# Transposing the attention quotients into their own bank, with the convolution copied out by ScalarE

## The chip, the cores and the metric

The kernel runs on one core of a Trainium2 chip. The metric is the device time of one launch in microseconds (us); lower is better. A core has TensorE (PE, with weight loads listed apart as PEld), VectorE (DVE), ScalarE (ACT), GpSimd (POOL), and SyncE (SP), which issues the plain DMAs. Each engine works through its own program in order and waits on semaphores for the others.

## The reference

One pre-norm transformer layer on 16 sequences of 512 tokens, width 128, float32:

```python
x = x + attention(layernorm(x))
x = x + moe(layernorm(x))
# attention: 8 heads of 16, rope on q and k, linear form
num = q @ (k^T v) * scale + sum(v);  den = q . sum(k) * scale + 512
o = (num / den + depthwise_conv5(v, w, b)) * (h @ Wg.T);  out = o @ Wo.T
# moe: softmax gate over 8 experts, top 2; silu(y @ w1[e] + b1[e]) @ w2[e] + b2[e], weighted and summed
```

## The kernel before

The program has two stages. The first (0 to about 309 us) does attention and routing, one sequence (a "batch" of 512 tokens) after another; the second multiplies tiles of 512 routed rows with the weights of one expert each and adds the two results of every token. The change lies in the first stage.

The first stage is a software pipeline written out by hand. Every engine has a function `step(i, par)`, called for i = -2 to 20, and `on(i, lag)` says whether the work that lags the newest batch by `lag` steps exists. So step i projects batch i, does the attention of batch c = i-1, adds the residual of batch i-2, gates (softmax and top 2) batch i-3 and sends batch f = i-4 to its experts. What stands in a `step` is the order on that engine; a semaphore wait holds everything behind it there.

The names that matter:

- TensorE: `qp` (two banks) holds the projections of q (L454, L455) and later in the same step the numerators and denominators of the batch before (L487 to L491, done: `num_psum`). `kvp` holds k and v (L504 to L506). `CV` (shown as conv) holds the convolution, 15 products (L422 to L424, called from L539). `XB` (rows) holds in turn the rank counts, transposed rows, the gate's logits (L511) and transposed rows again. `GW` (gate_wo) holds the output projection `wo` (L474) and then the gate projection.
- VectorE, head of a step: `kvbd` (L932), `q_c` and `q_s` (L941, L943), `nb` (L949, the scale and shift of both layernorms, needs `rs`), `place` (L895 to L899: `rk`, `tmp`, `slot_f`, `slots`, the row numbers to which batch f goes), `xres` (L955, residual), `rden` and `att` (L960, L965: the quotients num / den).
- VectorE, middle of a step: `k_c` and `k_s` (L981, L986), `shift_logits` (L851, L853), `oT` (L993), `choose` (softmax and top 2, from L861, with layernorm statistics between), which ends with `ve`, the variances (L823). In the first four steps it then splits expert weights (L903), after ScalarE has made the high halves (L617).
- GpSimd: `qrot` (L736), four indirect DMAs that scatter batch f to its first experts (L727; they wait for `slots`), `ktok` (L742, needs `k_s`), four more scatters, then `rs` (L749, a power, needs `ve`).

In this kernel the quotients are transposed by a product with the identity that adds them onto the convolution in its own bank:

```python
for j in range(SUB):
    last = nc.tensor.matmul(CV[:, j * P:(j + 1) * P], att[:, j, :], idn, start=False, stop=True,
                            skip_group_check=True)
```

`oT` then reads `CV`, adds the bias and multiplies by the gate, and the next convolution waits for it (`o_ready`).

Of the kernel before, what the change touches and what calls it, by code (L numbers as in the profile page):

```python
# [6 lines left out]
ALU = mybir.AluOpType  # L7
# [65 lines left out]
def build(nc, x, first, second, tables_k, table, w_experts, b_experts, out):  # L73
# [5 lines left out]
    with ExitStack() as ctx:  # L79
# [127 lines left out]
        rden = sa("rden", [P, SUB, H])  # L207
        att = sa("att", [P, SUB, D])
        oT = sa("oT", [P, S])
        yT = sa("yT", [P, S])  # L210
# [21 lines left out]
        def b_part(block, at, n):  # L232
# [11 lines left out]
            q_psum qp_psum q_sin q_rot kvp_psum k_sin ktok_ready vtok_ready conv_psum g_psum g_saved  # L244
            kv_psum vs_psum v_row v_low v_ends ks_masked num_psum rden_ready att_ready a_tr o_ready
            wo_psum x2_ready yn_ready w_kept y_tr yT_ready gate_psum lgs_ready
# [167 lines left out]
        def _(pe):  # L414
# [21 lines left out]
            def step(i, par):  # L436
# [12 lines left out]
                if on(i, 0):  # L449
                    after(pe, "xnTl_ready", b + 1)  # L450
                    after(pe, "att_ready", b - 1)
                    if i == 0:
                        pe.wait_ge(s["wsplit"], 2)
                    project(qp[:, 0:512], 0, par, "q_psum")  # L454
                    project(qp[:, 512:1024], 1, par, "qp_psum")  # L455
# [43 lines left out]
                if on(i, 0):  # L499
                    after(pe, "v_low", b)  # L500
                    for j in range(SUB):
                        rows = slice(PAD + j * P, PAD + (j + 1) * P)
                        dst = kvp[:, 2 * j * D:2 * (j + 1) * D]
                        nc.tensor.matmul(dst, xnT_h[par][:, rows], wproj_h[:, 3:5, :], start=True, stop=False)  # L504
                        nc.tensor.matmul(dst, xnT_h[par][:, rows], wproj_l[:, 3:5, :], start=False, stop=False)
                        last = nc.tensor.matmul(dst, xnT_l[par][:, rows], wproj_h[:, 3:5, :], start=False, stop=True)  # L506
                    last.then_inc(s["kvp_psum"], 1)
                if on(i, 3):
                    after(pe, "yT_ready", i - 2)
# [3 lines left out]
                    last.then_inc(s["gate_psum"], 1)  # L513
                if on(i, 1):

                    after(pe, "att_ready", c + 1)
                    for j in range(SUB):
                        last = nc.tensor.matmul(CV[:, j * P:(j + 1) * P], att[:, j, :], idn, start=False, stop=True,
                                                skip_group_check=True)
                    last.then_inc(s["a_tr"], 1)  # L520
                if on(i, -1):
# [9 lines left out]
                if on(i, 0):  # L531

                    after(pe, "o_ready", b)
                    if i == 0:
# [75 lines left out]
        def _(act):  # L610
# [15 lines left out]
            def step(i, par):  # L626
                b, c, e, o = i, i - 1, i - 3, 1 - par
                if on(i, 1):
                    after(act, "vs_psum", c + 1)
                    after(act, "num_psum", c)  # L630
                    nc.scalar.copy(vrow_h[0:1, 0:D], kvp[0:1, 0:D]).then_inc(s["v_row"], 1)
# [147 lines left out]
        def _(dve):  # L779
# [109 lines left out]

            def place(b, par):  # L890

                link = chain(b * RT_STEPS + 18)
                after(dve, "rank_psum", b + 1)
                ranks = XB[:, 0:SUB * E].rearrange("p (j e) -> p j e", j=SUB)
                nc.vector.tensor_tensor(rk[:], ranks, reg0, ALU.add).then_inc(s["rk_read"], 1)  # L895
                after(dve, "rk_read", b + 1)
                link(nc.vector.tensor_tensor(tmp16[:], oh[:], rk[:].unsqueeze(1).to_broadcast([P, TOP_K, SUB, E]), ALU.mult))
# [25 lines left out]
            def step(i, par):  # L923
# [27 lines left out]
                if on(i, 4):  # L951
                    place(i - 4, par)
                if on(i, 2):
                    after(dve, "wo_psum", d + 1)
                    nc.vector.tensor_tensor(batch(xres, d), GW[:].rearrange("p (j d) -> p j d", j=SUB), batch(xres, d),  # L955
                                            ALU.add).then_inc(s["x2_ready"], 1)
                if on(i, 1):
                    after(dve, "num_psum", c + 1)
# [15 lines left out]
                if hurry and has_ln(i):  # L974
                    variances(i, par)
                if on(i, 0):

                    after(dve, "kvp_psum", b + 1)
                    after(dve, "ktok_ready", b)
                    k = kvp[:].rearrange("p (j c) -> p j c", j=SUB)[:, :, 0:D]  # L980
                    nc.vector.tensor_tensor(k_c[:], k, tabk[:, 0], ALU.mult)  # L981

                    def halves(v, t):
# [3 lines left out]
                    last_k.then_inc(s["k_sin"], 1)  # L987
                if on(i, 3):
                    shift_logits(i - 3)
                if on(i, 1):  # L990
                    after(dve, "a_tr", c + 1)
                    after(dve, "wo_psum", c)
                    nc.vector.scalar_tensor_tensor(oT[:], CV[:], lb, gT[o][:], ALU.add,  # L993
                                                   ALU.mult).then_inc(s["o_ready"], 1)
                if on(i, 3):
# [176 lines left out]
```

## Time and profile before

| | |
|---|---|
| three timed runs | 599.57 us median (598.02 to 600.34) |
| the profiled execution | 602.37 us, of which the span of its instructions is 600.6 |
| TensorE busy in the span (matmul) | 511.1 us, 85% |
| VectorE busy | 462.8 us, 77% |
| GpSimd busy | 374.1 us, 62% |
| ScalarE busy | 297.4 us, 50% |
| mean granted TensorE clock | 0.925 of 2.4 GHz |

A busy time is a sum over the whole span. The "chain that ended last" starts from the last instruction and goes back, at each step to what released it or to the instruction before it on its engine; only work on that chain sets the time.

### The profile page before, as it was taken

The page shows a single profiled execution, that of the slowest core. Times are in us where ns is not written, and L with a number is a line of the kernel's source. Part 1 is how long each engine was busy: PE and PEld are TensorE (multiplying, and loading weights), DVE is VectorE, ACT ScalarE, POOL GpSimd, SP SyncE. Part 2 cuts the span into 40 slices and gives each one's busy share as a digit, 9 for nine tenths or more (in the row PEclk, how much of TensorE's full clock was granted, in tenths as well). Part 3 has the DMA queues.
Part 4 walks back from the last instruction along what each step waited for, and adds up shares of the span by engine and source line. Part 5 has one row for each costly group of instructions (what it writes and reads, how often), then busy time and mean ns, then how long its engine had stood idle before and what let it go on. Part 6 is the DMA issues. An engine that isn't in the chain of part 4 may idle for free.

```text
span 600.6 us, 10649 instructions
## 1 busy us (share of the span) xinstructions
PE 511.1 (85%) x2913; PEld 417.3 (69%) x2913; DVE 462.8 (77%) x1410; ACT 297.4 (50%) x658; POOL 374.1 (62%) x318
## 2 busy tenths in 40 slices
PE   2899899999999999983308999999999999999950
PEld 2787678777778777863207888878788877887730
DVE  6688889889979888866526878878788888887840
ACT  2435333344334333321204777677777776776640
POOL 3334367777776777677740000388878788888875
PEclk9999899999989998985557999999999999999985
DMA  8527878868886811111176676798999999999853
GB/s 296 150 70 207 313 254 301 299 214 284 286 284 244 287 50 39 34 39 42 56 277 214 233 265 233 261 290 272 285 286 315 303 304 302 314 298 293 237 146 66
DMA packets 66827, 134.23 MB, mean 224 GB/s; under 512 B 8144, under 2 KB 26704, under 8 KB 61648
## 3 DMA queue, kind: packets, MB, share of 16 engines
q1 hardware_dynamic: 51408, 116.23, 54.5%
q0 software_dynamic: 15360, 17.32, 13.2%
q8 instruction: 24, 0.39, 0.3%
q14 instruction: 35, 0.29, 0.2%
HBM read 29.83 MB, written 62.54 MB: 154 GB/s over the span
## 4 chain that ended last, share of the span: by engine, by line
PE 44%; POOL 22%; DVE 11%; issue 11%; DMA 6%; ACT 3%; POOLq 1%; SPq 1%; DVEq 0%; ACTq 0%
POOL rows_in L727 12%; POOL xres L768 4%; PE rows L417 4%; DMA wst<-wres 4%; PE qp L422 3%; PE qp L424 3%; PE qp L423 3%; PE kvp L422 3%; POOL rs L749 3%; PE kvp L423 3%; PE kvp L424 3%; PE conv L422 3%; PE conv L424 2%; PE conv L423 2%; POOL got L764 2%
## 5 line engine op out<-in xcount | busy, mean ns | idle before, releaser
L727 POOL DMA_INDIRECT rows_in<-yrow,slots x128 | 124.3, 971 | 54.3 <-issue 32.2
L764 POOL DMA_INDIRECT got<-rows_out,slots x64 | 66.3, 1036 | 94.5 <-issue 93.0
L768 POOL DMA_INDIRECT xres<-rows_out,slots x64 | 105.6, 1650 | 19.5 <-issue 19.2
L1081 DVE TENSOR_TENSOR hl<-hf,hh 128x512 fp32r<-128x512 f32 x156 | 108.8, 698 | 5.4
L697 ACT ACTIVATE hf<-qp,wst 128x512 f32<-128x512 f32 x104 | 72.1, 694 | 43.0 <-PE qp L424 38.3
L1079 DVE CAST hh<-hf 128x512 fp32r<-128x512 f32 x156 | 70.6, 452 | 25.9 <-ACT hf L697 24.8
L622 ACT ACTIVATE yrow<-xres,nb,rs 128x128 f32<-128x128 f32 x64 | 26.4, 482 | 71.6 <-DVE nb L949 71.6
L422 PE MATMUL qp<-xT_h,wst 128*128 128x512 f32 x104 | 45.5, 438 | 2.8 <-DVE xT_l L1049 1.6
L749 POOL TENSOR_TENSOR rs<-ve,half 128x8 f32<-128x8 f32 x20 | 36.0, 1801 | 18.2 <-DVE ve L823 17.7
L697 ACT ACTIVATE hf<-kvp,wst 128x512 f32<-128x512 f32 x52 | 36.0, 693 | 21.7 <-PE kvp L424 20.0
L683 ACT ACTIVATE yo<-gate_wo,wv 128x128 f32<-128x128 f32 x156 | 44.3, 373 | 0.8 <-PE gate_wo L417 0.7
L424 PE MATMUL qp<-xT_l,wst 128*128 128x512 f32 x104 | 41.5, 399 | 0.0
L423 PE MATMUL qp<-xT_h,wst 128*128 128x512 f32 x104 | 41.3, 397 | 0.0
L676 ACT CAST xT_h<-rows 128x512 fp32r<-128x512 f32 x39 | 22.9, 587 | 29.9 <-PE rows L417 28.7
L1049 DVE TENSOR_TENSOR xT_l<-rows,xT_h 128x512 fp32r<-128x512 f32 x39 | 26.6, 682 | 13.2 <-ACT xT_h L676 13.2
L417 PE MATMUL rows<-first_sb,xg 128*128 128x128 f32 x156 | 24.3, 280 | 13.6 <-DMA xg<-rows_in 13.6
L422 PE MATMUL conv<-xnT_h,wconv_h 128*128 128x512 f32 x80 | 32.3, 404 | 2.6 <-DVE oT L993 2.5
L622 ACT ACTIVATE xn<-xres,nb,rs 128x128 f32<-128x128 f32 x64 | 26.4, 485 | 16.1 <-DVE nb L949 16.1
L417 PEld LDWEIGHTS rows<-first_sb,xg 128*128 128x128 f32 x156 | 20.0, 144 | 18.9 <-issue 13.9
L423 PE MATMUL conv<-xnT_h,wconv_l 128*128 128x512 f32 x80 | 31.6, 396 | 0.0
L424 PE MATMUL conv<-xnT_l,wconv_h 128*128 128x512 f32 x80 | 31.6, 395 | 0.0
L736 POOL TENSOR_TENSOR qrot<-q_c,q_s 128x512 f32<-128x512 f32 x16 | 20.2, 1265 | 17.9 <-DVE q_s L943 17.9
(188 smaller groups left out, 1433.1 us busy)
## 6 DMA issues: line engine op xcount, KB each, us to landing
wst<-wres SPq DMA_DIRECT2D x39, 1030.5 KB, 5.2
rows_out<-tail SPq DMA_DIRECT2D x28, 1280.0 KB
xg<-rows_in SPq DMA_DIRECT2D x39, 272.0 KB, 3.6
rows_out<-yo SPq DMA_DIRECT2D x39, 256.0 KB, 3.3
wraw<-in_w_experts SPq DMA_DIRECT2D x8, 512.0 KB, 4.4
out_x<-xres SPq DMA_DIRECT2D x16, 256.0 KB, 3.6
rows_in<-tail SPq DMA_DIRECT2D x9, 272.0 KB, 2.1
rows_in<-yrow,slots POOLq DMA_INDIRECT x128, 4.8
```

The lines of the kernel that those rows point to most:

```text
L417: last = nc.tensor.transpose(dst[:, j * P:(j + 1) * P], src(j), idn)
L422: nc.tensor.matmul(dst, w_h, r_h, start=first, stop=False)
L423: nc.tensor.matmul(dst, w_l, r_h, start=False, stop=False)
L424: third = nc.tensor.matmul(dst, w_h, r_l, start=False, stop=last)
L622: last = nc.scalar.activation(dst[:, j, 0:D], xres[:, x_batch * SUB + j, :], ACT.Identity, bias=nb[o][:, at + j:at + j + 1], scale=rs[o][: ...
L697: nc.scalar.activation(hf[c][:], hbank(t, c), ACT.Silu, bias=b_part(wst[t % NBUF], c, 1)).then_inc(s["h_silu"], 1)
L727: nc.gpsimd.indirect_dma_start(rows_in, bass.IndirectOffsetOnAxis(ap=slots[:, f, k, j:j + 1], axis=0), rows_of(f)[:, j, :], None).then_inc ...
L749: nc.gpsimd.tensor_tensor(rs[par][:], ve[:], half[:], ALU.pow).then_inc(s["ln_rs"], 1)
L764: nc.gpsimd.indirect_dma_start(got[b % N_GOT][:, j, :], None, rows_out, bass.IndirectOffsetOnAxis(ap=slots[:, b, 1, j:j + 1], axis=0)).the ...
L768: nc.gpsimd.indirect_dma_start(xres[:, b * SUB + j, :], None, rows_out, bass.IndirectOffsetOnAxis(ap=slots[:, b, 0, j:j + 1], axis=0), com ...
L1079: nc.vector.tensor_copy(hh[c][:], hf[c][:]).then_inc(s["h_high"], 1)
L1081: nc.vector.tensor_tensor(hl[c][:], hf[c][:], hh[c][:].bitcast(F32), ALU.subtract).then_inc(s["h_low"], 1)
```

## The change

Four things are altered. TensorE transposes the quotients with its transpose operation into the first bank of `qp`, ahead of the gate's logits and no longer onto the convolution. ScalarE copies the convolution with its bias to `convb`, at the start of a step, and the next convolution waits for that copy (`cv_saved`). VectorE adds the two (`sumT`) and multiplies by the gate (`oT`), two instructions in place of one, ahead of `shift_logits` and `k_s`. And `place` is cut in two: reading the ranks (`regions`) stays, the rest follows the residual. The projection of q now waits for `o_sum` where it waited for `att_ready`.

```diff
@@ TensorE, projection of q
-                    after(pe, "att_ready", b - 1)
+                    after(pe, "o_sum", b - 1)
@@ TensorE, after the product for kvp
+                if on(i, 1):
+                    after(pe, "att_ready", c + 1)
+                    transposes(qp[:, 0:512], lambda j: att[:, j, :], "a_tr")
                 if on(i, 3):
                     after(pe, "yT_ready", i - 2)
...
-                if on(i, 1):
-
-                    after(pe, "att_ready", c + 1)
-                    for j in range(SUB):
-                        last = nc.tensor.matmul(CV[:, j * P:(j + 1) * P], att[:, j, :], idn, start=False, stop=True,
-                                                skip_group_check=True)
-                    last.then_inc(s["a_tr"], 1)
@@ TensorE, convolution
-                    after(pe, "o_ready", b)
+                    after(pe, "cv_saved", b)
@@ ScalarE, first thing in a step
+                if on(i, 1):
+                    after(act, "conv_psum", c + 1)
+                    after(act, "o_sum", c)
+                    nc.scalar.activation(convb[:], CV[:], ACT.Identity, bias=lb).then_inc(s["cv_saved"], 1)
@@ VectorE
-            def place(b, par):
-
-                link = chain(b * RT_STEPS + 18)
+            def regions(b):
+
                 after(dve, "rank_psum", b + 1)
                 ranks = XB[:, 0:SUB * E].rearrange("p (j e) -> p j e", j=SUB)
                 nc.vector.tensor_tensor(rk[:], ranks, reg0, ALU.add).then_inc(s["rk_read"], 1)
+
+            def place(b):
+
+                link = chain(b * RT_STEPS + 18)
                 after(dve, "rk_read", b + 1)
...
                 if on(i, 4):
-                    place(i - 4, par)
+                    regions(i - 4)
                 if on(i, 2):
                     after(dve, "wo_psum", d + 1)
                     nc.vector.tensor_tensor(batch(xres, d), GW[:].rearrange("p (j d) -> p j d", j=SUB), batch(xres, d),
                                             ALU.add).then_inc(s["x2_ready"], 1)
+                if on(i, 4):
+                    place(i - 4)
...
                     nc.vector.tensor_tensor(k_c[:], k, tabk[:, 0], ALU.mult)
+                if on(i, 1):
+                    after(dve, "a_tr", c + 1)
+                    after(dve, "cv_saved", c + 1)
+                    nc.vector.tensor_tensor(sumT[:], qp[:, 0:512], convb[:], ALU.add).then_inc(s["o_sum"], 1)
+                    after(dve, "o_sum", c + 1)
+                    after(dve, "wo_psum", c)
+                    nc.vector.tensor_tensor(oT[:], sumT[:], gT[o][:], ALU.mult).then_inc(s["o_ready"], 1)
+                if on(i, 3):
+                    shift_logits(i - 3)
+                if on(i, 0):
...
                     last_k.then_inc(s["k_sin"], 1)
-                if on(i, 3):
-                    shift_logits(i - 3)
-                if on(i, 1):
-                    after(dve, "a_tr", c + 1)
-                    after(dve, "wo_psum", c)
-                    nc.vector.scalar_tensor_tensor(oT[:], CV[:], lb, gT[o][:], ALU.add,
-                                                   ALU.mult).then_inc(s["o_ready"], 1)
```

How this stands in the built programs, in a step of the middle of the first stage. Line numbers after the change differ by 2 to 17.

VectorE, head of a step, from the layernorm scales to the quotients, before:

```order
L949 SCALAR_TENSOR_TENSOR nb<-mv,rs 128x8
L895 TENSOR_TENSOR rk<-rows,second_sb 128x32
L897 TENSOR_TENSOR tmp<-oh,rk 128x64
L898 TENSOR_REDUCE slot_f<-tmp 128x8
L899 CAST slots<-slot_f 128x8
L955 TENSOR_TENSOR xres<-gate_wo,xres 128x512
L960 RECIPROCAL rden<-qp 128x32
L965 TENSOR_TENSOR att<-qp,rden 128x256 x2
```

VectorE, the same place, after:

```order
L954 SCALAR_TENSOR_TENSOR nb<-mv,rs 128x8
L896 TENSOR_TENSOR rk<-rows,second_sb 128x32
L960 TENSOR_TENSOR xres<-gate_wo,xres 128x512
L902 TENSOR_TENSOR tmp<-oh,rk 128x64
L903 TENSOR_REDUCE slot_f<-tmp 128x8
L904 CAST slots<-slot_f 128x8
L967 RECIPROCAL rden<-qp 128x32
L972 TENSOR_TENSOR att<-qp,rden 128x256 x2
```

The residual `xres` has moved in front of `tmp`, `slot_f` and `slots`; `rden` still follows both.

VectorE, middle of a step, from the rotation of k to the start of the choice (`red<-ex`), before:

```order
L981 TENSOR_TENSOR k_c<-kvp,tabk 128x512
L986 TENSOR_TENSOR k_s<-kvp,tabk 128x32x8 x2
L851 TENSOR_REDUCE red<-lgs 128x4
L853 TENSOR_TENSOR lg<-lgs,red 128x32
L993 SCALAR_TENSOR_TENSOR oT<-conv,second_sb,gT 128x512
L861 TENSOR_REDUCE red<-ex 128x4
```

VectorE, the same place, after:

```order
L988 TENSOR_TENSOR k_c<-kvp,tabk 128x512
L992 TENSOR_TENSOR sumT<-qp,convb 128x512
L995 TENSOR_TENSOR oT<-sumT,gT 128x512
L853 TENSOR_REDUCE red<-lgs 128x4
L855 TENSOR_TENSOR lg<-lgs,red 128x32
L1003 TENSOR_TENSOR k_s<-kvp,tabk 128x32x8 x2
L863 TENSOR_REDUCE red<-ex 128x4
```

`k_s` has moved behind four instructions, two of them 512 wide, and there is one wide instruction more.

TensorE, from the last product for `kvp` to the gate projection, before:

```order
L506 MATMUL kvp<-wproj_h,xnT_l 128x256
L511 MATMUL rows<-second_sb,yT 128x8 x4
L518 MATMUL conv<-first_sb,att 128x128 x4
L417 MATMUL rows<-first_sb,xn 128x128 x4
L422 MATMUL gate_wo<-xnT_h,wproj_h 128x512
```

TensorE, the same place, after:

```order
L508 MATMUL kvp<-wproj_h,xnT_l 128x256
L419 MATMUL qp<-first_sb,att 128x128 x4
L516 MATMUL rows<-second_sb,yT 128x8 x4
L419 MATMUL rows<-first_sb,xn 128x128 x4
L424 MATMUL gate_wo<-xnT_h,wproj_h 128x512
```

The quotients' pass stands ahead of the logits and writes `qp`; the transposes of the next batch now follow the logits directly, which share their bank.

## Rows read from the trace of the kernel before

**Rows 1.** Chain that ended last, 103 to 139 us: start, length, engine, tile, line.

```profile
111.22 1.30 POOL ktok L742
...
117.47 1.69 POOL rs L749
...
121.07 0.18 DVE slots L899
...
121.29 0.74 issue
```

**Rows 2.** Timeline of GpSimd, first scatter of a batch: start, length, idle before and releaser.

```profile
90.70 1.03 POOL L727 DMA_INDIRECT rows_in<-yrow,slots  x1 [1.34 <-DVE slots L899]
...
168.98 1.03 POOL L727 DMA_INDIRECT rows_in<-yrow,slots  x1 [1.64 <-DVE slots L899]
...
186.32 1.03 POOL L727 DMA_INDIRECT rows_in<-yrow,slots  x1 [1.33 <-DVE slots L899]
...
250.38 1.03 POOL L727 DMA_INDIRECT rows_in<-yrow,slots  x1 [1.33 <-DVE slots L899]
...
277.54 0.96 POOL L727 DMA_INDIRECT rows_in<-yrow,slots  x1 [1.04 <-DVE slots L899]
```

**Rows 3.** Timeline of all engines, 118 to 122 us, head of a step.

```profile
118.06 1.14 PE L474 MATMUL gate_wo<-second_sb,oT 128*128 128x128 f32 x8
...
119.13 1.26 POOL L736 TENSOR_TENSOR qrot<-q_c,q_s 128x512 f32<-128x512 f32 x1
...
119.19 1.23 DVE L949 SCALAR_TENSOR_TENSOR nb<-mv,rs 128x8 f32<-128x8 f32 x1 [0.37 <-POOL rs L749]
...
121.15 0.68 DVE L955 TENSOR_TENSOR xres<-gate_wo,xres 128x512 f32<-128x512 f32 x1
...
121.75 0.35 DVE L960 RECIPROCAL rden<-qp 128x32 f32<-128x32 f32 x1
```

**Rows 4.** Timeline of all engines, 108 to 112 us, middle of a step.

```profile
108.67 0.69 DVE L981 TENSOR_TENSOR k_c<-kvp,tabk 128x512 f32<-128x512 f32 x1 [0.66 <-PE kvp L506]
...
109.28 1.14 PE L518 MATMUL conv<-first_sb,att 128*128 128x128 f32 x8
109.28 0.74 DVE L986 TENSOR_TENSOR k_s<-kvp,tabk 128x256 f32<-128x256 f32 x2
...
110.25 0.60 PE L417 MATMUL rows<-first_sb,xn 128*128 128x128 f32 x4
...
110.45 0.75 DVE L993 SCALAR_TENSOR_TENSOR oT<-conv,second_sb,gT 128x512 f32<-128x512 f32 x1
...
111.12 0.18 DVE L861 TENSOR_REDUCE red<-ex 128x4 f32<-128x32 f32 x1
```

**Rows 5.** Groups by line over the whole span: count, busy us, mean ns, idle before.

```profile
L1081 DVE TENSOR_TENSOR hl<-hf,hh 128x512 fp32r<-128x512 f32 x156 | 108.8, 698 | 5.4
...
L706 ACT ACTIVATE yTs<-conv,wst 128x512 f32<-128x512 f32 x13 | 8.9, 681 | 1.1 <-PE conv L424 1.1
```

**Rows 6.** Timeline of all engines, 540 to 576 us, second stage.

```profile
560.53 0.74 DVE L1081 TENSOR_TENSOR hl<-hf,hh 128x512 fp32r<-128x512 f32 x1
...
560.55 0.95 POOL L764 DMA_INDIRECT got<-rows_out,slots  x1 [0.30 <-issue]
```

**Rows 7.** Timeline of VectorE, 33 to 38 us, the weight split of a first step.

```profile
33.80 2.37 DVE L903 TENSOR_TENSOR wres<-wraw,wres 128x1024 fp32r<-128x1024 f32 x2
...
37.03 0.29 DVE L932 TENSOR_TENSOR kvbd<-kv,second_sb 128x128 f32<-128x128 f32 x1 [0.87 <-PE kv L446]
```

**Rows 8.** Timeline of all engines, 268 to 277 us, last steps of the stage.

```profile
268.74 2.05 PE L518 MATMUL conv<-first_sb,att 128*128 128x128 f32 x8
...
275.68 2.05 PE L474 MATMUL gate_wo<-second_sb,oT 128*128 128x128 f32 x8
```

**Rows 9.** Busy us by engine in one stretch, PEclk the granted clock (1.00 is 2.4 GHz).

```profile
166.00:184.00 18.00, 16.56 (x106) 13.71 (x104) 14.67 (x60) 6.12 (x17) 12.33 (x13) 0.91 0.75 261
```

**Rows 10.** Chain that ended last, 165 to 200 us, head of the step after a slow one.

```profile
183.85 1.23 DVE tmp L897
```

More of the change, by code:

```diff
@@ L208, in build @@
         att = sa("att", [P, SUB, D])
+        convb = sa("convb", [P, S])
+        sumT = sa("sumT", [P, S])
         oT = sa("oT", [P, S])
@@ L244, in build @@
             q_psum qp_psum q_sin q_rot kvp_psum k_sin ktok_ready vtok_ready conv_psum g_psum g_saved
-            kv_psum vs_psum v_row v_low v_ends ks_masked num_psum rden_ready att_ready a_tr o_ready
+            kv_psum vs_psum v_row v_low v_ends ks_masked num_psum rden_ready att_ready a_tr cv_saved o_sum o_ready
             wo_psum x2_ready yn_ready w_kept y_tr yT_ready gate_psum lgs_ready
@@ L975, in step @@
                     variances(i, par)
+                k = kvp[:].rearrange("p (j c) -> p j c", j=SUB)[:, :, 0:D]
                 if on(i, 0):
@@ L979, in step @@
                     after(dve, "ktok_ready", b)
-                    k = kvp[:].rearrange("p (j c) -> p j c", j=SUB)[:, :, 0:D]
                     nc.vector.tensor_tensor(k_c[:], k, tabk[:, 0], ALU.mult)
+                if on(i, 1):
[8 more added lines that the diff above has]
+                if on(i, 0):
                     def halves(v, t):
```

## The prediction

> **What bounds the kernel now.** I read the chain that ended last first. Between 90 and 260 us the reader is to see one loop in it: eight scatters of GpSimd with `ktok` between them, `rs`, then on VectorE `nb` and the four instructions of `place`, then 0.74 us until GpSimd's next scatter issues [rows 1]. The timeline of GpSimd confirms it: each batch's first scatter waits for `slots` [rows 2], and from 90.70 to 168.98 there are five such loops of 15.66 us. One loop, 168.98 to 186.32, takes 17.34; the four from there to 250.38 take 64.06, so three ordinary ones and one more of some 17. In the stretch of the long one the granted TensorE clock is 0.91 on average, so part of it ran at 1.2 GHz [rows 9]. TensorE is busy 85% of the span, but in this loop it is not what ends last; VectorE has 0.37 us to spare before `nb`, where it waits for `rs` [rows 3].
>
> A row to hold on to is `nb`: 1.23 us on eight columns, while `qrot` runs on GpSimd from 119.13 for 1.26 [rows 3]. After the long step it was `tmp` that took 1.23 [rows 10]. So a VectorE instruction with two inputs in SBUF stands still while GpSimd runs a two-input instruction. The Trainium skill says the same ("SBUF — State Buffer", Who interferes with whom): the two engines share a port that one of them holds for a whole instruction.
>
> **The change part by part.**
>
> *Rank pass behind the residual.* The output projection ends at 119.20, before `nb` is through [rows 3], so the residual need not wait; but it now stands between `nb` and `slots`, on the loop. It costs what it moves its successor by: 121.75 - 121.15 = 0.60 us [rows 3]. Nothing hides it: `qrot`, which could, is over when `nb` is. The step that follows `slots` on VectorE (`rden`) starts when it did.
>
> *The sum and `k_s`.* Before, `k_c` starts at 108.67, `k_s`, `red` and `lg` take from 109.28 to 110.45 (1.17), `oT` 0.67 more, and the choice starts at 111.12 [rows 4]. Now `sumT` and `oT` come after `k_c`. `sumT` reads PSUM like `k_c`, 0.61 [rows 4]; `oT` reads SBUF twice like the group of 698 ns, 0.70 [rows 5]. `k_s` so ends at 108.67 + 0.61 + 0.61 + 0.70 + 1.17 = 111.76, 1.74 later than its 110.02. GpSimd wanted it at 111.22 [rows 1], and 0.60 later now, at 111.82. With the time a semaphore takes, this is a tie; I book 0.05, bounds 0 and 0.15. The choice starts 0.64 later, about as much as the loop is later, so VectorE keeps a spare 0.3.
>
> *ScalarE's copy.* The nearest row is 681 ns [rows 5]. It comes where ScalarE waits for TensorE's next product; cost 0. If that idle time were gone, `yrow` would be later by at most 0.68.
>
> *Transposes.* The four products are 1.14 us in eight passes, four transposes 0.60 [rows 4]: TensorE is given 0.54 a step. But the next batch's transposes share a bank with the logits, and now follow them directly instead of the quotients; they wait for ScalarE to copy the logits out. I book no gain; the upper bound is the 0.54.
>
> *Convolution.* It no longer waits for `oT`; at 110.45 + 0.75 = 111.20 that ended [rows 4] just as the gate projection did, so an ordinary step gains nothing.
>
> *`oT` with two SBUF inputs.* It may meet scatters. In the second stage a gather of the same kind ran its 0.95 us beside such an instruction of 0.74, which started 0.02 ahead [rows 6]: nothing is lost.
> The Trainium skill's rule ("SBUF — State Buffer", Who interferes with whom) that two SBUF inputs on VectorE contend with a GpSimd instruction that reads SBUF would, taken to hold for scatters, add up to one `oT` a loop; the row above speaks against that.
>
> The sum, loop by loop:
> - First steps, no scatters yet: `k_s` is 1.31 later, with it everything behind it on ScalarE (the copy of v, then the high halves of the weights) and so VectorE's split. The split ended at 36.17 and `kvbd` then waited 0.87 for TensorE [rows 7]: 1.31 - 0.87 = 0.44 each for steps 1 and 2, and 0.64 in step 3, whose choice stands ahead of the split. Together 1.5 (0 to 3.3, when nothing of 1.31 is absorbed).
> - The loop that ends at 90.70: `nb` is not held in it, so `slots` was early and `k_s` will be late for GpSimd. Between the ordinary 0.65 and the whole 1.74: 0.9.
> - Eight ordinary loops by 0.60 + 0.05: 5.2 (4.8 to 6.0).
> - Two long ones. There `nb` passes ahead of `qrot`, and `tmp` is what is held [rows 10]; the residual fits under that hold, but `k_s` comes late. 0.3 together (0 to 1.3).
> - The last two, 250.38 to 277.54 [rows 2], then GpSimd runs through. `place` of batch 13 now waits for the projection that takes 2.05 at 1.2 GHz [rows 8] and for the residual, 0.60: 2.65. Ahead of it `oT` and half of the 2.05 of the quotients' pass [rows 8] leave the path to the choice, 0.67 + 1.02, less some 0.35 because the pass now delays the logits: 1.3. Net 1.3 (0.6 to 2.65).
>
> That is 9.2. In addition TensorE now waits longer in each loop (0.54 less work, 0.65 more time), and two of ten loops already began at 1.2 GHz. A loop that does costs 17.34 - 15.66 = 1.7 now; of that I take 1.2 for the changed kernel, since its ordinary loop is longer. I expect one more: 1.2. Sum 10.4.
>
> The profiled execution took 602.4 (span 600.6 and 1.8 around it), 2.8 above the median of the runs, 599.6. 602.4 + 10.4 = 612.8 for a profiled one; taken off the 2.8, **610.0**. The bounds of the terms (the first scatter loop 0.65 to 1.74) give 6.1 to 16.2 with the clock term at 0 to 1.2: 605.7 to 615.8 on the median.
>
> **The rivals.**
> 1. *TensorE sets the pace.* For it: 16.56 of 18.0 us busy in the long loop [rows 9], and the convolution is freed of a wait. Then 0.54 a step is a gain, 16 x 0.54 = 8.6: 591.0. Against it: `nb` waits for `rs`, first scatters for `slots` in all rows. It decides if TensorE's step is longer than GpSimd's loop. 0.06.
> 2. *More slow clock.* If all eight ordinary loops begin at 1.2 GHz, seven more by 1.2: 8.4, so 618.4. For it: the longer waits; against: eight of ten began at full clock with a wait in each. 0.14.
> 3. *The residual is hidden under `qrot`.* If VectorE becomes later than `rs`, by more than its spare 0.3, `nb` goes ahead of `qrot` and the residual runs while `tmp` would be held, as in rows 10. Then the ordinary loops cost nothing: 610.0 - 5.2 = 604.8. Against: VectorE and GpSimd are shifted alike by my sum. 0.12.
> 4. *`oT` holds the scatters* (the rule above; price 0.70 [rows 5], the place GpSimd's first four scatters): 11 x 0.70 = 7.7, 617.7. 0.03.
> 5. *It does nothing*: the first steps absorb everything, the loop keeps 15.66 because a wait I do not see takes the residual in. 600. 0.07.
>
> **How the numbers follow.** My forecast, 610.0 with its range of 605 to 616, has 0.58. Between 603 and 617 lie the forecast, the third rival, and most of what is between forecast and second; rivals 1 and 5 (0.13) and about half of 2 and 4 lie outside, 0.2 in all. Half a per cent, 3 us, is about what a measurement of this kernel can tell from no change. Slower by more than that: forecast, 2, 3, 4, together 0.87. Within: 0.07. Faster: 0.06.
>
> **What would show it.** Right: the distance between first scatters grows from 15.66 to about 16.3; in ordinary loops the chain shows `nb`, `rk`, `xres`, `tmp`; `nb` still takes 1.23; `ktok` starts within 0.2 of the end of the fourth scatter; GpSimd waits about 2.2 us for `slots` where it waited 1.64; the second stage is as long as before. Wrong: `nb` short and `tmp` long in most loops (rival 3); scatters above 1.0 us beside `oT` (rival 4); half-clock stretches at the head of most steps (rival 2); first scatters waiting less for `slots` than now (rival 1).

## The result and the profile after

Over ten runs each, taken on the same chips, the changed kernel took 617.28 us (614.68 to 619.31) and the kernel before 600.32 (598.02 to 606.43): a ratio of 1.0269, with a 95% interval of 1.0235 to 1.0303. The forecast was 610.0 with a range of 603 to 617: the direction was right, and the size fell short by 7, to the upper edge of the range (on the first three runs of before, 599.57, the ratio gives 615.7). Ratios here and below are not quotients of the medians, and they leave out runs in a slower state of the chip, of which among the experiments only the eighth has any (three of ten).

The profiled execution after took 614.03 us (span 612.2, mean granted clock 0.914), 11.7 more than that of before. The spans of the timed runs after are 612.9 to 617.5, so this profile is of one of the quickest executions.

The chain that ended last, 120 to 130 us: start, length, engine, tile, line.

```profile
120.36 1.69 POOL rs L751
...
122.08 1.24 DVE nb L954
123.31 0.10 DVE rk L896
123.42 0.60 DVE xres L960
124.01 0.14 DVE tmp L902
...
124.43 0.18 DVE slots L904
...
124.66 0.74 issue
125.40 1.03 POOL rows_in L729
```

It is the loop of [rows 1] with one piece more: `xres`, 0.60 us, stands between `rk` and `tmp`. `nb` is held as before (1.23 in [rows 3]).

The timeline of GpSimd, first scatters of four batches and the `ktok` between them: start, length, idle before and releaser.

```profile
107.79 1.03 POOL L729 DMA_INDIRECT rows_in<-yrow,slots  x1 [2.11 <-DVE slots L904]
114.14 1.29 POOL L744 TENSOR_TENSOR ktok<-k_c,k_s 128x512 f32<-128x512 f32 x1 [1.53 <-DVE k_s L1003]
125.40 1.03 POOL L729 DMA_INDIRECT rows_in<-yrow,slots  x1 [2.11 <-DVE slots L904]
130.31 1.29 POOL L744 TENSOR_TENSOR ktok<-k_c,k_s 128x512 f32<-128x512 f32 x1
141.58 1.03 POOL L729 DMA_INDIRECT rows_in<-yrow,slots  x1 [2.11 <-DVE slots L904]
```

These answer to [rows 2]. The wait for `slots` has grown from 1.64 in the loop at 168.98 to 2.11. But there are two kinds of loop now. That from 125.40 is 16.18 long and `ktok` waits for nothing; that from 107.79 is 17.61, and `ktok` waits 1.53 for `k_s`. Of the ten loops from 91.60 to 260.94, five are of 16.18 to 16.24 and five of 17.49 to 17.77. Before, eight of ten were of 15.65 to 15.69, and two of 17.34 and 17.04.

What tells the two kinds apart is the clock. Two stretches: their length, the busy us of PE, PEld, DVE, ACT and POOL, and behind these the granted clock (0.52 and 1.00):

```profile
107.10:110.50 3.40, 3.00 (x14) 3.00 (x15) 1.69 (x7) 2.19 (x6) 2.10 (x3) 0.52 0.95 341
125.00:141.00 16.00, 14.54 (x100) 11.91 (x100) 14.25 (x58) 6.48 (x18) 11.96 (x11) 1.00 0.56 199
```

The long loop begins with 3.4 us at 1.2 GHz, the short one has none. There are such stretches at the head of six loops that start between 91 and 261 us; before, at the head of two between 90 and 250. Here is what one does, in the timeline of all engines from 107 to 115 us:

```profile
107.50 1.12 PE L419 MATMUL rows<-first_sb,yrow 128*128 128x128 f32 x4 [1.18 <-ACT yrow L620]
...
111.05 0.69 DVE L988 TENSOR_TENSOR k_c<-kvp,tabk 128x512 f32<-128x512 f32 x1 [2.23 <-PE kvp L508]
...
111.65 0.96 POOL L729 DMA_INDIRECT rows_in<-yrow,slots  x1 [0.30 <-issue]
111.66 0.68 DVE L992 TENSOR_TENSOR sumT<-qp,convb 128x512 f32<-128x512 f32 x1
...
112.37 0.69 DVE L995 TENSOR_TENSOR oT<-sumT,gT 128x512 f32<-128x512 f32 x1
112.61 0.63 PE L419 MATMUL rows<-first_sb,xn 128*128 128x128 f32 x4 [0.36 <-ACT lgs L649]
...
113.30 0.75 DVE L1003 TENSOR_TENSOR k_s<-kvp,tabk 128x256 f32<-128x256 f32 x2
```

TensorE waits 1.18 us for `yrow`, the clock falls there, and the `kvp` products that follow run at half speed. VectorE so waits 2.23 for `k_c`, against 0.66 in [rows 4]. The length of TensorE's wait does not tell which loops these are. It is 1.11 to 1.24 in all ten. Behind the following one, from TensorE's timeline, the clock stayed up:

```profile
176.57 0.66 PE L419 MATMUL rows<-first_sb,yrow 128*128 128x128 f32 x4 [1.23 <-ACT yrow L620]
```

Before, the wait was 0.81 to 1.16 where there was one, and the two slow heads followed waits of 0.84 and 0.85. VectorE's wait of 2.23 is the same as in a long loop of before, where the timeline shows:

```profile
172.85 0.69 DVE L981 TENSOR_TENSOR k_c<-kvp,tabk 128x512 f32<-128x512 f32 x1 [2.23 <-PE kvp L506]
173.46 0.75 DVE L986 TENSOR_TENSOR k_s<-kvp,tabk 128x256 f32<-128x256 f32 x2
174.29 1.27 POOL L742 TENSOR_TENSOR ktok<-k_c,k_s 128x512 f32<-128x512 f32 x1 [0.48 <-DVE k_s L986]
174.33 1.28 DVE L853 TENSOR_TENSOR lg<-lgs,red 128x32 f32<-128x32 f32 x1
```

There `k_s` followed `k_c` directly, and GpSimd lost 0.48 at `ktok`. The larger part of that loop's delay came later: `ktok` held `lg` for 1.28, `oT` and the convolution, which waited for it, were late behind it, and so were the next projections of q, as GpSimd's timeline says:

```profile
183.72 1.26 POOL L736 TENSOR_TENSOR qrot<-q_c,q_s 128x512 f32<-128x512 f32 x1 [1.42 <-DVE q_s L943]
```

After the change the convolution does not wait for `oT`, and no `qrot` from 88 us on waits for `q_s`; but `sumT`, `oT`, `red` and `lg` stand between `k_c` and `k_s`, and GpSimd loses 1.53 at `ktok`. A slow head so costs about what it did: 17.65 against 16.21 on average now, 17.19 against 15.66 before. In these ten loops `oT` slowed no scatter (0.96 at 111.65); experiments 1 and 3 show that this depends on when it starts. That the pass of the next batch waits 0.36 for `lgs` was foreseen.

### The profile page after: what moved, and what is told of

It is laid out like the page before. It is cut to its first block, busy times and chain, and to the rows that moved or that the text cites. A ratio compares the mean times of both kernels' runs of the same rounds, so it can differ in the third digit from the quotient of the medians.

```text
span 612.2 us, 10584 instructions
## 1 busy us (share of the span) xinstructions
PE 508.2 (83%) x2849; PEld 416.1 (68%) x2849; DVE 469.1 (77%) x1426; ACT 307.0 (50%) x674; POOL 371.1 (61%) x318
## 4 chain that ended last, share of the span: by engine, by line
POOL 32%; PE 31%; issue 16%; DVE 11%; DMA 6%; ACT 2%; POOLq 1%; SPq 1%; DVEq 0%; ACTq 0%
POOL rows_in L729 18%; POOL xres L770 4%; POOL rs L751 4%; POOL got L766 4%; DMA wst<-wres 3%; PE qp L424 3%; PE qp L426 3%; PE qp L425 3%; PE kvp L426 3%; PE kvp L425 3%; PE kvp L424 3%; PE rows L419 3%; DVE nb L954 2%; POOL ktok L744 2%; PE gate_wo L419 2%
## 5 line engine op out<-in xcount | busy, mean ns | idle before, releaser
L770 POOL DMA_INDIRECT xres<-rows_out,slots x64 | 104.2, 1629 | 19.5 <-issue 18.9
L1089 DVE CAST hh<-hf 128x512 fp32r<-128x512 f32 x156 | 72.1, 462 | 25.7 <-ACT hf L699 25.3
L751 POOL TENSOR_TENSOR rs<-ve,half 128x8 f32<-128x8 f32 x20 | 33.9, 1697 | 15.1 <-DVE ve L825 14.8
L744 POOL TENSOR_TENSOR ktok<-k_c,k_s 128x512 f32<-128x512 f32 x16 | 20.6, 1288 | 30.8 <-DVE k_s L1003 30.3
L419 PE MATMUL rows<-first_sb,xg 128*128 128x128 f32 x156 | 24.3, 280 | 16.2 <-DMA xg<-rows_in 16.2
```

Of the source, the lines that this page charges most:

```text
L419: last = nc.tensor.transpose(dst[:, j * P:(j + 1) * P], src(j), idn)
L751: nc.gpsimd.tensor_tensor(rs[par][:], ve[:], half[:], ALU.pow).then_inc(s["ln_rs"], 1)
L770: nc.gpsimd.indirect_dma_start(xres[:, b * SUB + j, :], None, rows_out, bass.IndirectOffsetOnAxis(ap=slots[:, b, 0, j:j + 1], axis=0), com ...
L1089: nc.vector.tensor_copy(hh[c][:], hf[c][:]).then_inc(s["h_high"], 1)
```

## The experiments

Loop lengths (from one batch's first scatter to the next) are from each kernel's profiled execution, medians from timed runs, and ratios against the kernel before on the same chip. "Ordinary" loops run at full clock.

**1. `e1_place_first`: the changed kernel with the residual behind the rank pass again.**

```diff
                     regions(i - 4)
+                if on(i, 4):
+                    place(i - 4)
                 if on(i, 2):
                     after(dve, "wo_psum", d + 1)
...
-                if on(i, 4):
-                    place(i - 4)
```

> The changed kernel with the rank pass back ahead of the residual; k_s stays behind the sum and oT. Theory A (two delays lie beside each other: the residual of 0.60 us ahead of the rank pass, and k_s 1.74 us later against some 1.2 us to spare): the residual leaves the loop, but now ktok waits about 0.6 us for k_s, so an ordinary loop stays at 16.2 us and the time at 615 to 618. Rival B (the residual alone is the cost): the loop falls back to 15.66 us and the time to about 609.

615.91 us, 1.0239 (1.0165 to 1.0313). The first scatter again waits only 1.64 for `slots`, and in a long loop GpSimd's `ktok` waits longer for it, GpSimd's timeline says:

```profile
108.62 1.03 POOL L729 DMA_INDIRECT rows_in<-yrow,slots  x1 [1.64 <-DVE slots L904]
...
115.29 1.29 POOL L744 TENSOR_TENSOR ktok<-k_c,k_s 128x512 f32<-128x512 f32 x1 [1.85 <-DVE k_s L1003]
```

In an ordinary loop `ktok` waits 0.24, not the 0.6 expected, and the timeline of all engines shows something that was not expected:

```profile
129.72 0.69 DVE L995 TENSOR_TENSOR oT<-sumT,gT 128x512 f32<-128x512 f32 x1
129.96 1.28 POOL L729 DMA_INDIRECT rows_in<-yrow,slots  x1 [0.30 <-issue]
131.48 1.29 POOL L744 TENSOR_TENSOR ktok<-k_c,k_s 128x512 f32<-128x512 f32 x1 [0.24 <-DVE k_s L1003]
```

A scatter that starts 0.24 behind `oT` takes 1.28 instead of 0.96. It is so in all four ordinary loops of the ten from 90.89 (1.28 to 1.34) and in none of the six long ones. The loops are 16.2 or 17.5 to 17.8, as after the change. What the residual gives back, `k_s` takes in the long loops, and `k_s` (0.24) with the held scatter (0.32) in the ordinary ones. So the residual is not by itself what holds the changed kernel at 617.

**2. `e2_ks_first`: the changed kernel with `k_s` directly behind `k_c`** (then `sumT`, `red`, `lg`, `oT`); the rank pass stays behind the residual.

```diff
                     nc.vector.tensor_tensor(k_c[:], k, tabk[:, 0], ALU.mult)
...
+                    last_k.then_inc(s["k_sin"], 1)
+                if on(i, 1):
...
+                    nc.vector.tensor_tensor(sumT[:], qp[:, 0:512], convb[:], ALU.add).then_inc(s["o_sum"], 1)
+                if on(i, 3):
+                    shift_logits(i - 3)
...
```

> The changed kernel with k_s back right behind k_c, then the sum, the logits' shift and oT; the rank pass stays behind the residual. Theory A: ordinary loops stay at 16.2 us (the residual), but loops that begin at 1.2 GHz no longer wait 1.5 us more for k_s, so those fall from 17.6 to about 17.0 us: 611 to 614. Rival B (residual alone): 617, since ktok does not wait in ordinary loops. Rival C (the order of k_s is the whole cost): 600.

604.02 us, 1.005 (1.002 to 1.0081), better than expected by 7: `k_s`'s place is worth 13 of the 17 us. The reason is in a loop that begins at 1.2 GHz (186.3 to 189.7, granted clock 0.52), in the timeline:

```profile
189.50 0.69 DVE L988 TENSOR_TENSOR k_c<-kvp,tabk 128x512 f32<-128x512 f32 x1 [2.30 <-PE kvp L508]
190.11 0.74 DVE L994 TENSOR_TENSOR k_s<-kvp,tabk 128x256 f32<-128x256 f32 x2
...
191.02 1.29 POOL L744 TENSOR_TENSOR ktok<-k_c,k_s 128x512 f32<-128x512 f32 x1
```

`k_c` is as late as ever, but `ktok` waits for nothing. All ten loops from 89.20 to 250.54 are 15.85 to 16.24, slow heads or not. That is less than the 17.34 and 17.04 of before: the convolution starts at 192.33 without a wait, when `oT` has only begun (192.29), and the next `qrot` waits 0.49 for `q_s` where it waited 1.42. With `k_s` first the rest of the change makes a slow head nearly free, a gain that the prediction does not have; which part of it does so was not run by itself.

**3. `e3_both_first`: both undone**, the sum, the copy and the separate pass kept.

> The changed kernel with both moves undone: rank pass ahead of the residual, k_s right behind k_c. The transposes, ScalarE's copy and the two-instruction sum stay. Theory A: ordinary loops 15.66 us as in the kernel before, 598 to 603; the sum and the copy cost nothing on the loop. Rival D (the additional VectorE instruction of 0.6 us itself lengthens each loop): 608 or more.

604.62 us, 1.0054 (1.0022 to 1.0087): no better than the second, as its rival said in part. Of ten loops from 90.76 to 251.08 four are 15.66 or 15.67, five 16.14 to 16.25 and one 16.56. Three of the six longer ones begin at 1.2 GHz, the other three at full clock, so the clock is not what they have in common. All six have a scatter of 1.25 to 1.35 behind `ktok`, and the four short ones have none. The timeline of a longer one at full clock:

```profile
159.23 1.77 DVE L855 TENSOR_TENSOR lg<-lgs,red 128x32 f32<-128x32 f32 x1
159.64 1.30 POOL L744 TENSOR_TENSOR ktok<-k_c,k_s 128x512 f32<-128x512 f32 x1
160.92 0.68 DVE L1005 TENSOR_TENSOR oT<-sumT,gT 128x512 f32<-128x512 f32 x1
161.10 1.35 POOL L729 DMA_INDIRECT rows_in<-yrow,slots  x1 [0.17 <-issue]
```

`ktok` holds `lg`, so `oT` starts when `ktok` ends, 0.18 ahead of the next scatter, and that takes 1.35, where it takes 0.98 in a short loop (at 113.22). This is some 0.4 of the 0.59 that the loop is longer. The rest is `q_s`, for which `qrot` then waits 0.49, while the next first scatter waits 0.31 less for `slots`. In the kernel before, whose `oT` reads PSUM, a scatter 0.18 behind it took 0.98 (at 175.72). So the second VectorE instruction costs here through what it meets, and not by its own 0.6.

**4. `e4_before_residual_first`: the kernel before with the rank pass cut and put behind the residual**, and nothing else of the change.

> The kernel before with one part of the change alone: the rank pass cut in two and its rest put behind the residual. Theory A: the ordinary loop grows by 0.60 us to 16.25, so 606 to 609, more if further loops begin at 1.2 GHz. Rival E (the residual is hidden behind another wait): 600.

607.30 us, 1.0102 (1.0068 to 1.0137), as expected. The ordinary loops are 16.13 to 16.14, and the two with a slow head 17.00 and 16.91. The residual in that place costs 6.0 us by itself, 0.48 a loop.

**5. `e5_after_filler`: the changed kernel with six products more a step**, ahead of TensorE's wait for `yrow`. They write columns of `KV` that nothing reads.

```diff
+                if on(i, 3):
+                    for _n in range(6):
+                        nc.tensor.matmul(KV[:, 256:512], wproj_h[:, 0, :], wproj_h[:, 1:3, :], start=True, stop=True)
```

> The changed kernel, and in every step from 3 on TensorE does six more products of 128x256 (0.7 us at full clock) ahead of its wait for the layernormed rows; they go to unused columns of a PSUM bank, the output does not use them. Theory A (loops of 17.6 instead of 16.2 us are those that begin at 1.2 GHz, because TensorE stood still before): with the gap filled at most one or two such loops are left, and the time falls by 6 to 8 us, to 609 to 612. Rival F (the long loops have another cause, or the clock does not answer to this): 616 to 618, more if the products come in the way.

607.28 us, 1.0088 (1.0058 to 1.0118): doing more work, the kernel is 10.0 us faster than the changed kernel, 2 more than I expected at most. The window shows why (columns as above):

```profile
78.60:273.00 194.40, 181.51 (x1267) 150.32 (x1266) 169.47 (x678) 78.46 (x199) 140.66 (x130) 1.00 0.56 195
```

Full clock over the whole stretch, TensorE's wait for `yrow` down to 0.49 (at 110.46), ten loops of 16.16 to 16.24, and `ktok` waits in none of them. So the long loops come from the half-clock heads, and `k_s`'s late place is what lets them through to GpSimd.

**6 and 7. `e6_before_rank_ahead` and `e7_both_first_rank_ahead`: the whole rank pass ahead of `nb`**, in the kernel before and in that of the third experiment, an attempt at a faster one.

```diff
+                if on(i, 4):
+                    place(i - 4, par)
                 if has_ln(i - 1):
...
-                if on(i, 4):
-                    place(i - 4, par)
```

> The kernel before with the whole rank pass moved the other way, ahead of the layernorm's nb instead of behind the residual. It needs nothing that rs or nb give, so slots is ready while GpSimd still works on rs and qrot. Theory A (GpSimd's loop sets the time and the rank pass stands on it): the loop loses the wait of 1.64 us for slots and falls from 15.66 to 14.5 to 15.0 us, where VectorE or TensorE become the limit: 590 to 595. Rival G (TensorE or VectorE are the limit already): 599 to 602.

> The changed kernel with k_s right behind k_c and the rank pass ahead of nb. Theory A: GpSimd's wait for slots is gone as in the run on the kernel before; VectorE has 0.6 us more work per step than there, TensorE 0.5 us less, so the loop is 15.0 to 15.4 us, VectorE's own length, and the time 593 to 598. Rival H (TensorE is what limits once GpSimd does not): faster than the run on the kernel before, 586 to 590.

614.08 us, 1.0209 (1.0164 to 1.0254), and 612.62, 1.0172 (1.0125 to 1.0219): both forecasts wrong, on the other side. The chain of the sixth says where it went:

```profile
104.76 1.30 DVE tmp L897
...
106.45 0.18 DVE nb L951
...
106.72 0.13 ACT yrow L622
...
112.00 0.04 DVE lg L853
112.03 1.41 issue
113.44 0.75 DVE oT L993
...
114.23 0.50 PE conv L422
```

Now `qrot` holds `tmp`, and `nb` stands behind it. `nb` heads a second path (`yrow`, its transposes, `kvp`, `k_c`, `lg`, `oT`, the convolution, the next projections), and that one is the loop now, of 16.84 to 16.89 in the ordinary ones from 142.35 on. The path has a second hold, the 1.41 without a known cause behind `lg`. In the timeline `ktok` runs from 112.16, and `lg` lasts until it is through:

```profile
112.00 1.52 DVE L853 TENSOR_TENSOR lg<-lgs,red 128x32 f32<-128x32 f32 x1
```

How much of the loss is this hold and how much the late `nb` was not run. The seventh is lost in another way: its loops at full clock take 16.23 to 16.25, but seven of the ten from 90.75 begin at 1.2 GHz and take 17.19 to 17.64, with `k_s` first, and in each of the ten a scatter beside `oT` takes 1.35.

**8. `e8_before_filler`: the kernel before with the six products of the fifth.**

> The kernel before with the same six products more in TensorE's wait. Theory A: its two long loops (17.3 and 17.0 us) become ordinary, 3 us less, but the products may delay the head of a step by a few tenths: 597 to 601. Rival F: 601 or more.

602.46 us, 0.9976 (0.9934 to 1.0018): no difference that this measures. The loops from 124.53 to 249.90 are 15.65 to 15.69 without a long one, but two ahead of them, at full clock too, are 16.86 and 17.00 (15.68 and 15.65 before), which is most of what the two long ones had cost.

**9. `e9_before_ks_late`: the kernel before with `k_s` behind `lg` and `oT`**, and nothing else of the change.

```diff
                     nc.vector.tensor_tensor(k_c[:], k, tabk[:, 0], ALU.mult)
-
-                    def halves(v, t):
...
-                    last_k.then_inc(s["k_sin"], 1)
                 if on(i, 3):
                     shift_logits(i - 3)
...
                                                    ALU.mult).then_inc(s["o_ready"], 1)
+                if on(i, 0):
...
+                    last_k.then_inc(s["k_sin"], 1)
```

> The kernel before with one part of the change alone: k_s behind lg and oT (the order k_c, red, lg, oT, k_s), the sum, the copy and the rank pass as before. If k_s costs by its place, as in the comparison of the second experiment with the changed kernel: oT waits for the products that add the quotients until 110.45, so k_s ends at 111.86 where GpSimd wanted it at 111.22; ktok waits about 0.65 in an ordinary loop and some 1.5 in one that begins at 1.2 GHz, loops of 16.3, 608 to 614 us. If k_s cost only together with the two new instructions ahead of it: loops of 15.7, 600 to 603 us.

617.28 us, 1.0288 (1.0227 to 1.0349): this part alone makes a slowdown as large as that of the whole change, 3.3 more than I gave it at most. From 94.55 to 265.51 ordinary loops (16.4) and long ones (17.8) take turns, every second one beginning at 1.2 GHz. GpSimd's timeline of a long one:

```profile
186.38 1.29 POOL L742 TENSOR_TENSOR ktok<-k_c,k_s 128x512 f32<-128x512 f32 x1 [2.16 <-DVE k_s L993]
```

In the ordinary loop behind it the wait is 0.77, near the 0.65 expected. The extra slow heads, too, come with the late `k_s`, without the residual and without the additional instructions.

**10 and 11. `e10_before_rank_mid` and `e11_both_first_rank_mid`: the rank pass between `q_c` and `q_s`**, so that `qrot` should hold neither `tmp` nor `nb`; again an attempt at a faster kernel.

```diff
                     nc.vector.tensor_tensor(q_c[:], qp[:, 0:512], cosT, ALU.mult)
+                if on(i, 4):
+                    place(i - 4, par)
+                if on(i, 0):
                     after(dve, "qp_psum", b + 1)
```

> The kernel before with the whole rank pass between q_c and q_s, ahead of nb. The ranks are there at 102.1 and q_c ends at 102.2, so the pass costs q_s and with it qrot some 0.8, but qrot then holds neither tmp nor nb: nb starts at 103.7, ahead of qrot, and slots is there before GpSimd's scatters want it. Theory: the first scatter follows qrot directly, 0.7 earlier than now, yrow too; loops of 14.9 to 15.1, 592 to 596 us. Rival, by which the sixth experiment failed: the later qrot makes numerators, quotients and what follows late, and VectorE with TensorE sets a loop of 16 or more, 603 to 612 us.

> The third experiment's kernel (sum, copy and separate pass kept, rank pass ahead of the residual, k_s first) with the rank pass between q_c and q_s. Theory: as the kernel before with the same edit, 592 to 597 us. Rival: VectorE, which has one wide instruction more in this kernel, sets the loop: 15.7 to 16.2, 600 to 605 us.

613.93 us, 1.0221 (1.0155 to 1.0287), and 612.89, 1.0214 (1.0148 to 1.0281): wrong again. The head of the step is as I wished, `nb` takes 0.15 and the first scatter follows `qrot` 0.17 later. But in the middle of the step the timeline of the tenth shows:

```profile
216.57 0.95 POOL L727 DMA_INDIRECT rows_in<-yrow,slots  x1 [0.30 <-issue]
...
217.05 1.85 DVE L853 TENSOR_TENSOR lg<-lgs,red 128x32 f32<-128x32 f32 x1
217.54 1.30 POOL L742 TENSOR_TENSOR ktok<-k_c,k_s 128x512 f32<-128x512 f32 x1
218.82 0.74 DVE L994 SCALAR_TENSOR_TENSOR oT<-conv,second_sb,gT 128x512 f32<-128x512 f32 x1
```

GpSimd, earlier now against VectorE, runs `ktok` as soon as the fourth scatter is over, and `lg`, 32 columns, takes 1.85 us. `oT` and the convolution wait behind it: loops of 16.84 to 16.87, and two of 17.88 that begin at 1.2 GHz. The eleventh is lost otherwise. All its ten loops from 91.54 begin at 1.2 GHz and take 16.98 to 17.05; `lg` takes 0.69 in that from 108.54, and in each a scatter beside `oT` takes 1.35 or 1.36.

**12. `e12_rank_mid_lg_first`: the tenth with `red` and `lg` ahead of `k_s`.**

```diff
                     nc.vector.tensor_tensor(k_c[:], k, tabk[:, 0], ALU.mult)
+                if on(i, 3):
+                    shift_logits(i - 3)
+                if on(i, 0):
...
-                if on(i, 3):
-                    shift_logits(i - 3)
```

> The tenth experiment's kernel with red and lg between k_c and k_s. There lg started at 217.05 and took 1.85 us, until GpSimd's ktok, which starts at 217.54 as soon as k_s and the fourth scatter are done, was through; oT came 1.74 late behind it, and with it the convolution and the rest of a loop of 16.85. Theory: the held lg is what failed there. Ahead of k_s it is through before ktok can start and takes 0.2; oT starts at about 218.3 where it started at 218.82 plus its wait, the convolution 1.2 earlier; loops of 15.6 to 15.8, 598 to 602 us, no better than the kernel before. Rival: the loop is set by the late q_s and qrot, and lg's hold is only a filling of spare time: loops stay at 16.5 to 16.9, 609 to 614 us.

608.15 us, 1.0126 (1.0095 to 1.0157), 6 less than the tenth and 6 above the upper end of what I expected. `lg` is free:

```profile
211.37 0.19 DVE L853 TENSOR_TENSOR lg<-lgs,red 128x32 f32<-128x32 f32 x1
```

Its ordinary loops are 15.59 to 15.61, within the 15.6 to 15.8 of the theory, 1.26 shorter than the tenth's. So the hold was the cause in the tenth. But only three of its nine loops from 107.34 to 257.27 are ordinary; the six from 154.15 on begin at 1.2 GHz and take 17.2. No version here beats the kernel before by more than its measurement can tell.

## Why the prediction came out as it did

**Right.** GpSimd's loop through `slots` stayed the bound; the residual entered it with the 0.60 forecast; an ordinary loop is 16.2 (five make 81.07 us, against 15.66 before: 0.55 more each, 0.65 forecast); `nb` stayed held at 1.24; the first scatter waits 2.11 (2.2 forecast); `ktok` waits for nothing in four of the five ordinary loops and 0.15 in the fifth; nothing of the 0.54 given to TensorE was a gain in an ordinary loop (rival 1 fell); the second stage is as long as before (290.6 us from the last scatter's end, 291.4 before). Experiment 4 bears out the residual by itself.

**Right by luck: `oT` and the scatters.** In the ten loops `oT` held no scatter, so rival 4 does not show in the sum. But the reason given, one gather that started 0.02 behind such an instruction in [rows 6], does not carry. Scatters that start 0.1 to 0.24 behind the new `oT` take 1.28 to 1.43, in experiments 1, 2, 3, 7 and 11 and in the last steps of the changed kernel itself (1.43 at 280.23). In its loops `oT` happens to end before GpSimd's next instruction starts (129.24 and 129.26) or to have at most 0.04 left.

**The term that was mis-sized: loops that begin at 1.2 GHz.** I booked "one more loop beginning at 1.2 GHz", 1.2 us, and 0.3 for the two that were there. In the ten loops from 91.60 there were five instead of two, and each took 17.65 on average, 1.44 above an ordinary one: the price was near, the number was not. The sum by loops: eight that were ordinary before, 8 x 0.55 = 4.4; two long ones, from 17.19 to 17.65, 0.9; three more, 3 x 1.44 = 4.3; together 9.6, of 9.66 measured (169.34 against 159.68). My terms for the same ten made 6.7. The 0.3 for the two long ones failed in its mechanism too: it let the residual hide under a held `tmp`, but now `q_s` is in time behind a long loop, `nb` is held again, and the first scatter waits 2.11 there as elsewhere (1.33 before). So the profiled execution agrees with the second rival in kind, with three loops more and not seven. In the timed runs, which are up to 5 us longer, there may be more; that is an inference from their spans and granted clocks (0.907 in the longest, 0.916 in the shortest), as no trace of them is here.

**Why these loops were thought cheap.** I weighed `k_s` in an ordinary loop alone, called it "a tie" and booked 0.05. That is what it costs there. In a long loop there is no such slack: `k_c` starts 3.26 behind the first scatter instead of 1.82, and with 1.6 us of other work between `k_c` and `k_s` nearly all of that reaches `ktok`. Experiment 2 takes this away (604.0) with the slow heads still there, experiment 5 takes the slow heads away (607.3) with `k_s` still late. Either takes off 10 us or more of the 17.

**Why there were more of them.** My reason, that TensorE "now waits longer in each loop (0.54 less work, 0.65 more time)", does not hold as it stands. Experiment 2 has the same work and the same 16.15, and three slow heads from 89 to 251, experiment 3 has three and experiment 4 two. The kernels with the late `k_s` have five or six (after, experiments 1 and 9), with the residual early or not. It is not the new transposes: experiment 9 does not have them, experiments 2 and 3 do. So as long as the rank pass stands at one of these two places, the late `k_s` brings them, as far as one trace of each kernel can say; by which step, the runs do not settle. One difference can be read: behind a slow head of before, TensorE does not wait for `yrow` at all (186.30, 250.35), while in the changed kernel it waits in every loop. The late `k_s` is not the only way to them: with the rank pass elsewhere experiment 7 has seven in ten loops and experiment 11 ten, both with `k_s` first, and experiment 12 six in nine with `k_s` hardly late.

The parts do not add up: the residual alone costs 6.0, the late `k_s` alone (with the convolution still waiting for `oT`) 16.5, the whole change 17.0. A first scatter that is late lets `ktok` start later, and so hides `k_s`; in the long loops of experiment 1 the wait that the residual had filled came back at `ktok` (1.85 to 2.17, against 1.41 to 1.70).

**Smaller terms.** The first steps were booked at 1.5 and cost 0.26 by the fifth `qrot` (70.14 against 69.88), so there was more room than the 0.87 of [rows 7] told: the `kvbd` shown there starts 0.37 later now (37.40), but the `qrot` behind it only 0.08 (39.28 against 39.20). The first scatter loop cost 0.64 (18.70 against 18.06; 0.9 booked). The last loops, to the end of the last scatter, cost 1.85 (60.66 against 58.81; 1.3 booked), where the sixth slow head lies and the held scatter of 1.43. Together 0.26 + 0.64 + 9.66 + 1.85 = 12.4 us of the stage, 0.8 of them given back in the second; the span grew by 11.6. That this is near my 10.4 is partly luck: the first steps and the ordinary loops were booked too high, the long loops too low.

**Left open.** Why TensorE's clock falls in one loop and not in the next, and why more often with the late `k_s`, is not shown. Shown is that in the changed kernel it falls at TensorE's wait for `yrow`, and that six products ahead of that wait ended it. Waits of equal length went both ways, and in experiments 11 and 12 it falls in loops without that wait. How often it fell in the timed runs is not traced.

## What to carry to other kernels

Before moving an instruction that another engine waits for, look for its slack in the worst loops of the trace as well as in the usual ones: here a place that cost next to nothing in most loops cost 1.4 in those that began at half clock (against experiment 2), and there were more of them. An edit that looks bad on the chain (0.60 in every loop) can be the small part of the bill, so undo the parts one by one, and expect that their prices don't add. When GpSimd becomes earlier, ask which small VectorE instruction its next two-input instruction will meet: the sixth and the tenth experiment both had `lg` held in this way, and freeing it won back 6 us of the tenth. And when a wide VectorE instruction gets a second input in SBUF, ask which scatter starts behind it.

## What was not expected of the hardware

Filler work kept the clock up. Filling 0.7 us of TensorE's wait of 1.18 in each loop ended all half-clock heads from 78.6 to 273 us and made the kernel 10 us faster, while it did six products more a step. In the kernel before, with two slow heads, the same filler won nothing that can be measured.

A VectorE instruction can hold a scatter. The new `oT` reads SBUF twice; scatters that start 0.1 to 0.24 behind it take 1.28 to 1.43 instead of 0.96 to 0.98 (1.35 in all ten loops of the seventh experiment). The old `oT`, with one input in PSUM, holds none: behind it, at the same 0.18 or 0.19, they take 0.98 or 0.99 (every loop of the sixth). A scatter that starts 0.02 ahead of the new `oT` takes 0.96 (third experiment, 110.77).

The hold between GpSimd and VectorE can begin before GpSimd's instruction is seen to start. In the tenth experiment `lg` starts at 217.05, 0.49 ahead of `ktok`, and still ends only after it. A scatter was running, and `k_s`, for which `ktok` waits, was done. The scatter alone does not do it: in the kernel before, `tmp` of two inputs takes 0.19 in the middle of one (at 113.19). With the scatters over and `ktok` not yet released (twelfth), `lg` took 0.19. The Trainium skill ("SBUF — State Buffer", Who interferes with whom) says that of the two engines the one that issues first keeps the shared port for a whole instruction. The rows agree if a `ktok` that is queued behind the scatter counts as issued; by the start times in the trace alone they would not.
